# A transformer layer on one core: moving low halves to GpSimd and spreading the first rotations

## The chip, the cores and the metric

The kernel runs on one core of one Trainium2 chip. The metric is the device time of the launch in microseconds (us). Three runs of the kernel before gave 1268.00, 1267.03 and 1268.87 us, median 1268.0. The engines are TensorE (PE), VectorE (DVE), ScalarE (ACT), GpSimd (POOL) and SyncE (SP, which only issues DMAs here). Every engine takes its own instructions in the order in which they stand; semaphores are all that ties one engine to another.

## The reference, cut to what matters

```
x  : 8 sequences x 512 tokens x 256 channels, float32; 16 heads of 16 channels
q, k, v = split(x @ Wqkv); q, k rotated (rope)
scores over the last 128 tokens only; softmax; out = (weights @ v) @ Wout
x  = layernorm(x + out)
h  = silu(x @ w1.T * s1) * (x @ w2.T * s2)            # 256 -> 1024
h  = gelu(h @ h1.T * sh1); h = gelu(h @ h2.T * sh2)   # 1024 -> 1024, twice
x  = layernorm(x + h @ w3.T * s3)                     # 1024 -> 256
```

## The kernel before, in words

The 4096 tokens are eight blocks of 512. Float32 products are made from three passes of a rounded format: each operand is split into a high half (a rounded copy, mostly by ACT) and a low half (the operand less its high half, by DVE or POOL), and TensorE runs high x high, high x low and low x high.

The program runs in steps T. A block has 16 attention steps: four head groups of four heads, and in each four tiles of 128 queries. In step T, TensorE computes the scores of tile T (`scores`, lines 785 to 804), DVE merges two halves of them and takes the row minimum (`merge`, 1339), ACT takes the exponentials one step later (`exponentials`), DVE the reciprocal and POOL the product with it two steps later (`normalise`, 1718: the tile `prob`), TensorE transposes three steps later (`prob_transpose`, 806), DVE masks the transposed tile into `probT` (`masks`, 1358), and TensorE weighs the values (`weigh`, 817) four steps later. When a head group is weighed, ACT copies it as `head_hi` (`head_top`, 1103), DVE subtracts for `head_lo` (`head_low`, 1378), and SP moves both to `attT`.

Beside this each block has "misc" products in one shared PSUM bank: A and B (the first and second rotation halves of q and k, for each of two halves of the heads), V (two pairs of value tiles), P (output projection) and N (transposes for the feed-forward part). The tables `QK_A`, `QK_B`, `V_STEP` and so on at the top give the step of each, relative to the block. After A, DVE makes two products with cosine and sine (`rope_first`, 1316), after B two more (`rope_second`, 1322); POOL adds them (`rotate`, 1666), ACT copies `qk_hi`, POOL subtracts `qk_lo` (1673), SP stores both to memory and loads them back in another layout as `qk_s`.

The feed-forward part of block 0 (`piece`, 865) starts at step 24. From there TensorE has products of that part in every step. In steps 0 to 23, the ramp, it has attention alone, and where a step has no misc product it runs five dummy products (`warm`, 896; three in the steps listed in `TIGHT`). POOL also splits the first three weight slots (`ring_lo`, 1692) and the inputs of blocks 1 and 2 (`xT_lo`, 1681, in steps 1 and 17) in the ramp. The ramp's values of block 0 come another way: DVE rotates the first half of the heads in one piece (`first_rotate(0, half0)`, 1477), and SP and ACT each issue four DMAs (`move_whole`, 430) that bring the rows of the first head group to `qk_s`.

Of the kernel before, what the change touches and what calls it, by code (L numbers as in the profile page):

```python
# [7 lines left out]
ALU = mybir.AluOpType  # L8
# [6 lines left out]
P = 128  # L15
# [17 lines left out]
SLOT = 64  # L33
PARTS = 3 * HD
H8 = H // 2
NQK = 3
# [11 lines left out]

LOAD_2, SPLIT_2 = 16, 17
QK_LOAD = (13 - 16, 13 - 16, 3, 4)  # L50
# [6 lines left out]

TIGHT = (5, 7)

# [27 lines left out]
SLOT_COLS = 4 * 2 * P  # L87
SLOT_STEP = (-2, -1, 0, 2, 3, 4, 6, 8, 8, 10, 11, 12)
RAW_STEP = (7, 12, 17) + tuple(FFN_AT + (4 * j - 6) // 3 for j in range(NRING, SLOTS))
# [84 lines left out]


def ffn_block(T, step=0):

    return att_block(T, FFN_AT + step)


def misc_uses(T, early):

    uses = []
    for kind, steps in (("A", QK_A), ("B", QK_B), ("V", V_STEP), ("P", PROJ_STEP), ("N", TURN_STEP)):
        for n, step in enumerate(steps):
            b = (proj_block if kind == "P" else att_block)(T, step)
# [40 lines left out]
def build(nc, x, xT, wqkv, wout, wffn, wh2, w3, s1, s2, sh1, sh2, s3, cos, sin, lower, upper, bias, ident, out):  # L227
    x_v = x.rearrange("(b t p) d -> b p t d", b=NB, t=NT)
    out_v = out.rearrange("(b t p) d -> b p t d", b=NB, t=NT)
    with ExitStack() as ctx:  # L230
# [147 lines left out]
        qk_in = [sem(f"qk_in{i}") for i in range(NQK)]  # L378
        v_ready = sem("v_ready")
        score_done, copied, merged, low_ready = sem("score_done"), sem("copied"), sem("merged"), sem("low_ready")  # L380
        exp_done, probT_done, mask_done = sem("exp_done"), sem("probT_done"), sem("mask_done")
        head_done, head_read = sem("head_done"), sem("head_read")
        inv_ready, prob_ready = sem("inv_ready"), sem("prob_ready")
        head_hi_ready, att_in = sem("head_hi_ready"), [sem("att_in0"), sem("att_in1")]
        res_read = sem("res_read")
# [43 lines left out]

        def move_whole(eng, g, r):  # L430

            for j in range(2):
                at, lo = HALF * (GH * g + r + 2 * j), SLOT * r
                for qk in range(2):
                    eng.dma_start(qk_s[g][lo:lo + HD, qk, j].bitcast(F32),
                                  half0[64 * qk + at:64 * qk + at + HALF]).then_inc(qk_in[g], 16)

# [11 lines left out]
        def _(sp):  # L449
# [154 lines left out]

            sp.wait_ge(rope_sum, rotated(0, 0))
            move_whole(sp, 0, 0)
            sp.wait_ge(first_done, 6)
            sp.dma_start(xT_raw[:], xT[1]).then_inc(xT_in, 16)
            for r in range(2):
                move_whole(sp, 1, r)  # L610
            store_high(0, 1)
# [4 lines left out]
            for T in range(STEP_END):  # L616
                for hf in range(2):
                    b = att_block(T, QK_B[hf] + 3)
# [17 lines left out]
                for hg in range(NG):  # L636
                    b = att_block(T, QK_LOAD[hg])
                    if b is not None and (b > 0 or hg == 3):
                        load_qk(b, hg)
# [69 lines left out]
        def _(pe):  # L709
# [75 lines left out]
            def scores(T):  # L785

                b, s = divmod(T, STEPS)
                g, i = T // NT, s % NT
                src = qk_s[g % NQK]
                if i == 0:  # L790
                    pe.wait_ge(qk_in[g % NQK], qk_count(g))
                k0, n = max(i - 1, 0) * P, 2 * P if i else P
                for j in range(2):
                    for r in range(2):
                        if j == 0:
                            wait_count(pe, merged, 2 * (T - 1) + r + 1)
# [129 lines left out]
            def attention_step(T):  # L926

                scores(T)
                uses = misc_uses(T, True) + misc_uses(T, False)
                last = [use for use in uses if (use[0], use[2]) in RAMP_LAST]  # L930
                for use in uses:
                    if use not in last:
                        misc(*use)
                if not uses or T == FFN_AT - 1:
                    warm(ps_ffn[2], wq_hi[:, 0, 0:P], wq_hi[:, 1, 0:TB],
                         WARM_TIGHT if T in TIGHT else WARM_STEP)
                if T >= LAG_TURN:
# [130 lines left out]
        def _(act):  # L1068
# [34 lines left out]
            def head_top(b, hg):  # L1103

                g = NG * b + hg
                act.wait_ge(head_done, NT * (g + 1))
                wait_count(act, att_in[g % 2], 32 * (g // 2))
                act.activation(head_hi[g % 2][:, :], ps_head[:, :], ACT.Copy).then_inc(head_hi_ready, 1)

            def bx_top(b, kc):  # L1110
# [12 lines left out]
            def h0_top(b, m):  # L1123

                act.wait_ge(gate_ready, KH * b + m + 1)
                if b == 0:
                    act.wait_ge(qk_out, QK_STORES)
                    for g in range(WHOLE):
# [102 lines left out]
            for cols in (slice(0, 2 * D), slice(2 * D, 3 * D)):  # L1231
                act.activation(wq_hi[:, 1, cols], wq_f[:, 1, cols], ACT.Copy).then_inc(wattn_hi, 1)
            act.wait_ge(rope_sum, rotated(0, 0))
            move_whole(act, 0, 1)
            qk_top(0, 1)
# [5 lines left out]
            for T in range(STEP_END):  # L1241
# [36 lines left out]
                for hf in range(2):  # L1278
                    a = att_block(T, QK_B[hf] + 2)
                    if a is not None and a > 0:  # L1280
                        qk_top(a, hf)
# [32 lines left out]
        def _(dve):  # L1314
# [12 lines left out]
            def rotations(T):  # L1327

                for hf in range(2):
                    a = att_block(T, QK_A[hf] + 1)  # L1330
# [3 lines left out]
                    a = att_block(T, QK_B[hf] + 1)  # L1334
# [156 lines left out]

            first_rotate(0, half0)
            first_rotate(1, rope_p)
# [11 lines left out]
            for T in range(STEP_END):  # L1505
# [55 lines left out]
                if T == WO_STEP + 1:  # L1561
                    dve.wait_ge(wattn_hi, 4)
                    dve.tensor_tensor(wo_lo[:], wo_f[:], wo_hi[:].bitcast(F32), ALU.subtract).then_inc(wattn_split, 1)
                a = split_block(T)
# [99 lines left out]
        def _(pool):  # L1664
# [8 lines left out]
            def qk_bottom(b, hf):  # L1673
# [101 lines left out]
            for T in range(STEP_END):  # L1775
                f = (T - FFN_AT) % STEPS
                b = ffn_block(T, f)
                if LAG_NORM <= T < STEPS * NB + LAG_NORM:
                    normalise(T - LAG_NORM)
                for hf in range(2):  # L1780
                    a = att_block(T, QK_B[hf] + 1)
                    if a is not None and a > 0:
                        rotate(a, hf)
# [9 lines left out]
                for hf in range(2):  # L1793
                    a = att_block(T, QK_B[hf] + 2)
# [8 lines left out]
                if a is not None:  # L1803
                    x_bottom(a)
# [83 lines left out]
```

## Time and profile before

| what | value |
|---|---|
| median of three runs | 1268.0 us |
| profiled execution, its own time | 1267.81 us |
| its span | 1265.1 us |
| PE busy | 1240.1 us (98% of the span) |
| DVE, ACT, POOL busy | 812.4, 646.6, 515.0 us |
| feed-forward part of block 0 begins | 104.54 us |
| PE idle before 104.5 us | 12.3 us |

The span is what the profile shows of the program; some 2.7 us of the execution's time lie around it. PE idle before 104.5 us is the length of the first five stretches (104.5) less their busy time (17.69, 19.34, 18.04, 16.97 and 20.17). The dummy products count as busy. Half of the idle time of PE that the span holds (25.0) lies there, and 9.3 in its last 65 us.

### The profile page before, as it was taken

To read this page: it belongs to the slowest core of one execution; us is meant where nothing else is said; L and a number is where in the kernel's file an instruction comes from. 1 tells how busy PE (TensorE), PEld (TensorE's weight loads), DVE (VectorE), ACT (ScalarE), POOL (GpSimd) and SP (SyncE) were. 2 spreads that over 40 slices of the span, in tenths; PEclk is the share of its full clock that TensorE was granted. 3 is DMA by queue.
4 is the path that set the end of the run, shared out by engine and by line. 5 is a ranking of instruction groups with operands and counts; after the bars stand their busy time and mean duration, and the time that the engine had idled before them with its cause. 6 is when DMAs were issued, how large, how long until landed. Compare 5 with 4: busy or idle time off the path is not lost.

```text
span 1265.1 us, 21736 instructions
## 1 busy us (share of the span) xinstructions
PE 1240.1 (98%) x7246; PEld 999.1 (79%) x7246; DVE 812.4 (64%) x1508; ACT 646.6 (51%) x1858; POOL 515.0 (41%) x540
## 2 busy tenths in 40 slices
PE   9989999999999999999999999999999999999997
PEld 6566777778778778778777778888888888888886
DVE  6989767746856855865865852329667457557544
ACT  4767655644644644644644641456465274274332
POOL 4566423632642542542453661429554025014201
PEclk9999999999999999999999999999999999999999
DMA  6784897886886787687689967897885765674521
GB/s 164 213 236 118 258 334 266 226 286 205 225 278 206 226 269 222 205 257 252 196 230 322 346 237 269 292 340 279 319 327 188 242 214 179 210 258 166 175 92 50
DMA packets 110382, 296.49 MB, mean 234 GB/s; under 512 B 13376, under 2 KB 22208, under 8 KB 110144
## 3 DMA queue, kind: packets, MB, share of 16 engines
q1 hardware_dynamic: 110032, 294.46, 72.5%
q8 instruction: 58, 0.95, 0.3%
q10 hardware_dynamic: 240, 0.66, 0.2%
q14 instruction: 52, 0.43, 0.1%
HBM read 205.93 MB, written 80.22 MB: 226 GB/s over the span
## 4 chain that ended last, share of the span: by engine, by line
PE 90%; DMA 3%; DVE 2%; POOL 2%; SPq 1%; issue 1%; ACT 0%; ACTq 0%; DVEq 0%; POOLq 0%
PE bank L892 39%; PE bank L1047 24%; PE bank L981 7%; PE bank L814 5%; PE bank L802 4%; PE bank L827 4%; PE bank L719 3%; PE bank L739 2%; PE bank L728 1%; DMA ring_raw<-in_wffn 1%; PE bank L899 1%; DMA xT_raw<-in_xT 1%; DMA ring_lo<-w_lo_d 0%; PE bank L782 0%; PE bank L1022 0%
## 5 line engine op out<-in xcount | busy, mean ns | idle before, releaser
L1047 PE MATMUL bank<-op_hi,wc 128*128 128x512 f32 x880 | 281.3, 390 | 0.0
L1722 POOL TENSOR_TENSOR prob<-prob,inv 128x512 f32<-128x512 f32 x128 | 133.2, 1042 | 219.6 <-DVE inv L1376 219.6
L892 PE MATMUL bank<-h_hi,ring_hi 128*128 128x512 f32 x512 | 206.2, 403 | 2.3 <-DVE ring_lo L1445 2.0
L892 PE MATMUL bank<-h_hi,ring_lo 128*128 128x512 f32 x512 | 200.2, 391 | 0.0
L892 PE MATMUL bank<-h_lo,ring_hi 128*128 128x512 f32 x512 | 199.5, 390 | 0.0
L1098 ACT ACTIVATE prob<-merged_s,low 128x128 f32<-128x128 f32 x512 | 198.5, 398 | 0.0
L1047 PEld LDWEIGHTS bank<-op_hi,wc 128*128 128x128 f32 x880 | 165.4, 188 | 33.4
L1047 PE MATMUL bank<-op_lo,wc 128*128 128x512 f32 x440 | 171.9, 391 | 0.0
L1088 ACT ACTIVATE merged_s<-bank 128x256 f32<-128x256 f32 x192 | 63.2, 381 | 197.1 <-PE bank L802 197.1
L1454 DVE TENSOR_TENSOR op_lo<-r,op_hi 128x512 fp32r<-128x512 f32 x112 | 96.8, 868 | 48.7 <-ACT op_hi L1179 48.5
L1352 DVE COPY_PREDICATED merged_s<-take_s,bank 128x256 f32<-128x256 uint8 x192 | 73.9, 440 | 75.9 <-ACT merged_s L1088 75.5
L892 PEld LDWEIGHTS bank<-h_hi,ring_hi 128*128 128x128 f32 x512 | 96.3, 188 | 21.2 <-DVE ring_lo L1445 2.5
L892 PEld LDWEIGHTS bank<-h_hi,ring_lo 128*128 128x128 f32 x512 | 96.0, 188 | 21.0
L892 PEld LDWEIGHTS bank<-h_lo,ring_hi 128*128 128x128 f32 x512 | 96.4, 188 | 17.7
L1689 POOL TENSOR_TENSOR h_lo<-h_s,h_hi 128x512 fp32r<-128x512 f32 x64 | 82.4, 1297 | 67.8 <-ACT h_hi L1131 67.7
L1179 ACT ACTIVATE op_hi<-r 128x512 fp32r<-128x512 f32 x112 | 67.6, 619 | 80.4 <-PE bank L1047 77.5
L892 PE MATMUL bank<-bx_hi,ring_hi 128*128 128x512 f32 x256 | 103.8, 406 | 0.5 <-DVE bx_lo L1417 0.4
L1366 DVE COPY_PREDICATED probT<-lower_s,bank 128x512 f32<-128x512 uint8 x128 | 94.0, 734 | 15.5 <-PE bank L814 14.6
L1098 ACT ACTIVATION_READ_ACCUMULATOR prob<-merged_s,low 128x1 f32 x512 | 100.9, 197 | 0.0
L892 PE MATMUL bank<-bx_hi,ring_lo 128*128 128x512 f32 x256 | 100.0, 391 | 0.0
L892 PE MATMUL bank<-bx_lo,ring_hi 128*128 128x512 f32 x256 | 99.7, 389 | 0.0
L1705 POOL TENSOR_SCALAR vareps<-cmeanvar 128x2 f32<-128x2 f32 x16 | 5.7, 354 | 225.9 <-DVE cmeanvar L1403 225.8
(143 smaller groups left out, 2565.7 us busy)
## 6 DMA issues: line engine op xcount, KB each, us to landing
ring_hi<-w_hi_d SPq DMA_DIRECT2D x84, 512.0 KB, 5.7
ring_lo<-w_lo_d SPq DMA_DIRECT2D x84, 512.0 KB, 7.1
wc<-wc_d SPq DMA_DIRECT2D x84, 512.0 KB, 3.5
qk_s<-qk_d SPq DMA_DIRECT2D x120, 192.0 KB, 7.1
h_d<-h_s SPq DMA_DIRECT2D x64, 256.0 KB, 5.6
r<-h_d SPq DMA_DIRECT2D x64, 256.0 KB, 6.2
qk_d<-qk_hi SPq DMA_DIRECT2D x28, 512.0 KB, 6.1
wc_d<-wc SPq DMA_DIRECT2D x28, 512.0 KB, 5.0
```

Of the source, the lines that this page charges most:

```text
L814: mm = pe.transpose(ps_probT[:, c * P:(c + 1) * P], prob[T % NPROB][:, c, :], ident_s[:, :])
L892: mm = pe.matmul(acc[:, :], w, a, start=(first and n == 0), stop=(last and n == 2))
L981: mm = pe.matmul(ps_y[b % 2][t // 2][:, (t % 2) * D:(t % 2 + 1) * D], a, w, start=(u % KH == 0 and t % 2 == 0 and n == 0), stop=(u % KH == ...
L1047: mm = pe.matmul(ps_tile[m][:, :], wt, a, start=(o in OPENS and kk == 0 and n == 0), stop=(kk == QK - 1 and n == 2), skip_group_check=True)
L1088: act.activation(merged_s[T % 2][:, r::2, :], ps_score[r][:, :].rearrange("p (h n) -> p h n", h=2)[:, :, P:2 * P], ACT.Copy).then_inc(copi ...
L1098: a = act.activation(prob[T % NPROB][:, c, :], merged_s[T % 2][:, c, :], ACT.Exp, bias=low[T % 2][:, c:c + 1], scale=-1.0, accum_out=total ...
L1179: act.activation(op_hi[O % NOP][:, kk, :], source[o][:, kk, :], ACT.Copy).then_inc(op_high, 1)
L1352: dve.copy_predicated(dst, take_s[:].unsqueeze(1).broadcast_to([P, 2, P]), src).then_inc(merged, 1)
L1366: op = dve.copy_predicated(probT[i][:, :, 0:P], lower_s[:].unsqueeze(1).broadcast_to([P, GH, P]), turned)
L1454: dve.tensor_tensor(op_lo[O % NOP][:, kk, :], source[o][:, kk, :], op_hi[O % NOP][:, kk, :].bitcast(F32), ALU.subtract).then_inc(op_split, 1)
L1689: pool.tensor_tensor(h0_lo[:, m, :], h0_s[m % 2][:], h0_hi[:, m, :].bitcast(F32), ALU.subtract).then_inc(h0_split, 1)
L1722: pool.tensor_tensor(p[:], p[:], inv[T % 2][:].unsqueeze(2).broadcast_to([P, GH, P]), ALU.mult).then_inc(prob_ready, 1)
```

## The change: what it does

- The first rotation of block 0 is done in two halves of 256 tokens, and each half is moved by its own DMAs: eight on each of the queues of SP and ACT in place of four. The scores of step 2 wait for the second half.
- A and B of the first half of the heads of block 1, and all that follows from them, stand one step earlier (`qk_block`). `TIGHT` names step 6 in place of 5 and 7.
- `head_lo` of block 0's second and third head groups and `wo_lo` (the low half of the output weights) are made by POOL. As POOL doesn't read PSUM here, ACT makes a second copy of the head group into `head_lo`, and POOL subtracts in place.
- The split of block 2's input is at step 18 (17 before); TensorE's V product of it stands last in step 19, and that step also gets five dummy products.
- The load of weight slot 7 stands one step earlier in each block from the second on.

```
-LOAD_2, SPLIT_2 = 16, 17
+LOAD_2, SPLIT_2 = 16, 18
-TIGHT = (5, 7)
+TIGHT = (6,)
-SLOT_STEP = (-2, -1, 0, 2, 3, 4, 6, 8, 8, 10, 11, 12)
+SLOT_STEP = (-2, -1, 0, 2, 3, 4, 6, 7, 8, 10, 11, 12)
+POOL_HEADS = (1, 2)
+def qk_block(T, step, hf):
+    if hf == 0 and att_block(T + 1, step) == 1:
+        return 1
+    b = att_block(T, step)
+    return b if (b, hf) != (1, 0) else None
...
-            sp.wait_ge(rope_sum, rotated(0, 0))
-            move_whole(sp, 0, 0)
+            for half in range(2):
+                sp.wait_ge(first_half, half + 1)
+                move_whole(sp, 0, 0, HALVES[half], (qk_in[0], second_in)[half])
...
+                if T == 2:
+                    pe.wait_ge(second_in, 16 * MOVES)
...
-                last = [use for use in uses if (use[0], use[2]) in RAMP_LAST]
+                last = [use for use in uses if (use[0], use[2]) in RAMP_LAST or use == ("V", 2, 0)]
...
-                if not uses or T == FFN_AT - 1:
+                if not uses or T in (SPLIT_2 + 1, FFN_AT - 1):
...
                 act.activation(head_hi[g % 2][:, :], ps_head[:, :], ACT.Copy).then_inc(head_hi_ready, 1)
+                if g in POOL_HEADS:
+                    act.activation(head_lo[g % 2][:, :].bitcast(F32), ps_head[:, :], ACT.Copy).then_inc(head_copied, 1)
...
-            first_rotate(0, half0)
+            for half in range(2):
+                tok = HALVES[half]
...
+                dve.tensor_tensor(half0[:, 1, tok], rope_p[:, 1, tok], rope_q[:, 1, tok], ALU.add).then_inc(first_half, 1)
...
-                    if a is not None:
+                    if a is not None and NG * a + hg not in POOL_HEADS:
                         head_low(a, hg)
...
+            def head_low(g):
+                pool.wait_ge(head_copied, POOL_HEADS.index(g) + 1)
+                pool.wait_ge(head_read, g)
+                pool.tensor_tensor(head_lo[g % 2][:, :], head_lo[g % 2][:, :].bitcast(F32), head_hi[g % 2][:, :].bitcast(F32),
+                                   ALU.subtract).then_inc(head_read, 1)
+            def wo_bottom():
+                pool.wait_ge(wattn_hi, 4)
+                pool.tensor_tensor(wo_lo[:], wo_f[:], wo_hi[:].bitcast(F32), ALU.subtract).then_inc(wattn_split, 1)
...
+                for g in POOL_HEADS:
+                    if T == HEAD_STEP[g]:
+                        head_low(g)
+                if T == WO_STEP + 1:
+                    wo_bottom()
```

On POOL, steps 8 to 11 stand so in the kernel before (`prob0`, `prob1`, `prob2` are the three buffers that `normalise` goes through; the first row is that of step 8, the score tile 6):

```order
L1722 TENSOR_TENSOR prob0_101<-prob0_101,inv0_112 128x512
L1695 TENSOR_TENSOR ring_lo0_68<-ring_raw0_67,ring_hi0_66 128x1024
L1722 TENSOR_TENSOR prob1_102<-prob1_102,inv1_113 128x512
L1670 TENSOR_TENSOR rope_p_90<-rope_p_90,rope_q_91 128x512
L1671 TENSOR_TENSOR rope_p_90<-rope_p_90,rope_q_91 128x512
L1722 TENSOR_TENSOR prob2_103<-prob2_103,inv0_112 128x512
L1679 TENSOR_TENSOR qk_lo_93<-rope_p_90,qk_hi_92 128x1024
L1722 TENSOR_TENSOR prob0_101<-prob0_101,inv1_113 128x512
```

And so in the changed kernel, from the new `wo_lo` in step 7 to the new `head_lo` in step 11 and the tile after it:

```order
L1720 TENSOR_TENSOR wo_lo_121<-wo_f_128,wo_hi_120 128x512
L1763 TENSOR_TENSOR prob0_101<-prob0_101,inv0_112 128x512
L1699 TENSOR_TENSOR rope_p_90<-rope_p_90,rope_q_91 128x512
L1700 TENSOR_TENSOR rope_p_90<-rope_p_90,rope_q_91 128x512
L1736 TENSOR_TENSOR ring_lo0_68<-ring_raw0_67,ring_hi0_66 128x1024
L1763 TENSOR_TENSOR prob1_102<-prob1_102,inv1_113 128x512
L1708 TENSOR_TENSOR qk_lo_93<-rope_p_90,qk_hi_92 128x1024
L1763 TENSOR_TENSOR prob2_103<-prob2_103,inv0_112 128x512
L1763 TENSOR_TENSOR prob0_101<-prob0_101,inv1_113 128x512
L1714 TENSOR_TENSOR head_lo1_117<-head_lo1_117,head_hi1_115 128x512
L1763 TENSOR_TENSOR prob1_102<-prob1_102,inv0_112 128x512
```

The two additions of `rotate` (`rope_p`) have moved ahead of `ring_lo0` and of tile 7 (`prob1`), and `qk_lo` ahead of tile 8 (`prob2`); `wo_lo` and `head_lo1` are new.

On POOL, steps 15 to 19 of the kernel before, from the rotation of the second half of the heads of block 1 to tile 17 (`prob2`, last row):

```order
L1670 TENSOR_TENSOR rope_p_90<-rope_p_90,rope_q_91 128x512
L1671 TENSOR_TENSOR rope_p_90<-rope_p_90,rope_q_91 128x512
L1722 TENSOR_TENSOR prob2_103<-prob2_103,inv0_112 128x512
L1679 TENSOR_TENSOR qk_lo_93<-rope_p_90,qk_hi_92 128x1024
L1722 TENSOR_TENSOR prob0_101<-prob0_101,inv1_113 128x512
L1684 TENSOR_TENSOR xT_lo_89<-xT_raw_88,xT_hi_87 128x1024
L1722 TENSOR_TENSOR prob1_102<-prob1_102,inv0_112 128x512
L1695 TENSOR_TENSOR ring_lo2_74<-ring_raw2_73,ring_hi2_72 128x1024
L1722 TENSOR_TENSOR prob2_103<-prob2_103,inv1_113 128x512
```

The same stretch of the changed kernel:

```order
L1699 TENSOR_TENSOR rope_p_90<-rope_p_90,rope_q_91 128x512
L1700 TENSOR_TENSOR rope_p_90<-rope_p_90,rope_q_91 128x512
L1714 TENSOR_TENSOR head_lo0_116<-head_lo0_116,head_hi0_114 128x512
L1763 TENSOR_TENSOR prob2_103<-prob2_103,inv0_112 128x512
L1708 TENSOR_TENSOR qk_lo_93<-rope_p_90,qk_hi_92 128x1024
L1763 TENSOR_TENSOR prob0_101<-prob0_101,inv1_113 128x512
L1763 TENSOR_TENSOR prob1_102<-prob1_102,inv0_112 128x512
L1725 TENSOR_TENSOR xT_lo_89<-xT_raw_88,xT_hi_87 128x1024
L1736 TENSOR_TENSOR ring_lo2_74<-ring_raw2_73,ring_hi2_72 128x1024
L1763 TENSOR_TENSOR prob2_103<-prob2_103,inv1_113 128x512
```

`head_lo0` now stands between the rotation and tile 14 (first `prob2`), and `xT_lo` behind tile 16 (`prob1`), right ahead of `ring_lo2`.

## Rows read from the trace of the kernel before

**Rows 1.** Busy time by stretch of the span: microseconds, engines, PE clock, DMA share.

```profile
60.00:80.00 20.00, 16.97 (x126) 10.64 (x125) 18.57 (x41) 15.46 (x62) 13.54 (x10) 1.00 0.90 268
80.00:104.50 24.50, 20.17 (x160) 14.97 (x159) 20.22 (x49) 14.41 (x60) 13.13 (x20) 0.93 0.58 145
...
250.00:600.00 350.00, 350.00 (x2186) 275.92 (x2185) 225.51 (x470) 178.92 (x645) 144.23 (x150) 1.00 0.78 238
```

**Rows 2.** DVE in order of time: start, us, line, work [idle before <- releaser].

```profile
10.21 0.69 DVE L1483 TENSOR_TENSOR rope_p<-bank,cos_s 128x512 f32<-128x512 f32 x1 [0.86 <-PE bank L719]
...
45.75 0.72 DVE L1347 TENSOR_TENSOR merged_s<-bank,bias_s 128x256 f32<-128x256 f32 x2
...
48.44 0.76 DVE L1352 COPY_PREDICATED merged_s<-take_s,bank 128x256 f32<-128x256 uint8 x2
...
57.44 0.69 DVE L1382 TENSOR_TENSOR head_lo<-bank,head_hi 128x512 fp32r<-128x512 f32 x1
...
59.49 0.72 DVE L1366 COPY_PREDICATED probT<-lower_s,bank 128x512 f32<-128x512 uint8 x1
...
78.06 0.69 DVE L1440 CAST xT_hi<-xT_raw 128x1024 fp32r<-128x1024 f32 x1 [1.05 <-DMA xT_raw<-in_xT]
...
89.85 0.75 DVE L1352 COPY_PREDICATED merged_s<-take_s,bank 128x256 f32<-128x256 uint8 x2
```

**Rows 3.** POOL in order of time.

```profile
45.91 1.04 POOL L1722 TENSOR_TENSOR prob<-prob,inv 128x512 f32<-128x512 f32 x1 [4.19 <-DVE inv L1376]
46.91 2.40 POOL L1695 TENSOR_TENSOR ring_lo<-ring_raw,ring_hi 128x1024 fp32r<-128x1024 f32 x1
49.25 1.05 POOL L1722 TENSOR_TENSOR prob<-prob,inv 128x512 f32<-128x512 f32 x1
51.20 1.28 POOL L1670 TENSOR_TENSOR rope_p<-rope_p,rope_q 128x512 f32<-128x512 f32 x1 [0.89 <-DVE rope_p L1325]
...
54.89 2.39 POOL L1679 TENSOR_TENSOR qk_lo<-rope_p,qk_hi 128x1024 fp32r<-128x1024 f32 x1 [0.17 <-ACT qk_hi L1081]
...
70.17 1.27 POOL L1670 TENSOR_TENSOR rope_p<-rope_p,rope_q 128x512 f32<-128x512 f32 x1 [1.54 <-DVE rope_p L1325]
...
78.83 2.37 POOL L1684 TENSOR_TENSOR xT_lo<-xT_raw,xT_hi 128x1024 fp32r<-128x1024 f32 x1 [1.58 <-DVE xT_hi L1440]
...
84.47 1.04 POOL L1722 TENSOR_TENSOR prob<-prob,inv 128x512 f32<-128x512 f32 x1
```

**Rows 4.** PE in order of time: dummies, scores, transposes, values, feed-forward.

```profile
15.55 3.36 PE L899 MATMUL bank<-wq_hi 128*128 128x512 f32 x14
19.51 0.71 PE L802 MATMUL bank<-qk_s 16*128 16x128 f32 x8 [0.59 <-DMA qk_s<-half]
...
43.07 0.44 PE L802 MATMUL bank<-qk_s 48*128 48x128 f32 x4 [0.23 <-DMA qk_s<-qk_d]
...
52.53 0.63 PE L814 MATMUL bank<-ident_s,prob 128*128 128x128 f32 x4 [0.91 <-DVE probT L1368]
...
55.35 0.60 PE L814 MATMUL bank<-ident_s,prob 128*128 128x128 f32 x4
...
58.54 0.60 PE L814 MATMUL bank<-ident_s,prob 128*128 128x128 f32 x4
...
81.35 0.36 PE L728 MATMUL bank<-wq_hi,xT_hi 128*128 128x256 f32 x1 [1.28 <-POOL xT_lo L1684]
...
86.09 0.66 PE L814 MATMUL bank<-ident_s,prob 128*128 128x128 f32 x4
...
104.54 0.50 PE L892 MATMUL bank<-bx_hi,ring_hi 128*128 128x512 f32 x1 [0.45 <-DVE bx_lo L1417]
```

**Rows 5.** DMA issues of the first moves, on the queues of SP and ACT.

```profile
14.05 3.09 SPq L435 DMA_DIRECT2D qk_s<-half  x4
```

**Rows 6.** The same view of the ACT queue: its four moves.

```profile
14.05 3.45 ACTq L435 DMA_DIRECT2D qk_s<-half  x4
```

**Rows 7.** Busy time by stretch, as rows 1, at a drop of the PE clock.

```profile
82.00:83.00 1.00, 1.00 (x7) 1.00 (x6) 0.89 (x2) 0.17 (x2) 1.00 (x2) 0.53 0.08 33
```

More of the change, by code:

```diff
@@ L185, in misc_uses @@
         for n, step in enumerate(steps):
-            b = (proj_block if kind == "P" else att_block)(T, step)
+            b = qk_block(T, step, n) if kind in "AB" else (proj_block if kind == "P" else att_block)(T, step)
             if b is not None and (b > 0 or step >= 0) and ((kind, n) in EARLY and (kind, b) != ("P", NB - 1)) == early:
@@ L379, in build @@
         v_ready = sem("v_ready")
+        first_half, second_in = sem("first_half"), sem("second_in")
         score_done, copied, merged, low_ready = sem("score_done"), sem("copied"), sem("merged"), sem("low_ready")
@@ L383, in build @@
         inv_ready, prob_ready = sem("inv_ready"), sem("prob_ready")
+        head_copied = sem("head_copied")
         head_hi_ready, att_in = sem("head_hi_ready"), [sem("att_in0"), sem("att_in1")]
@@ L428, in rotated, with move_whole @@
             return 2 * b + hf + 1
-        def move_whole(eng, g, r):
+        def move_whole(eng, g, r, tok, landed):
             for j in range(2):
@@ L434, in move_whole @@
                 for qk in range(2):
-                    eng.dma_start(qk_s[g][lo:lo + HD, qk, j].bitcast(F32),
-                                  half0[64 * qk + at:64 * qk + at + HALF]).then_inc(qk_in[g], 16)
+                    eng.dma_start(qk_s[g][lo:lo + HD, qk, j, tok].bitcast(F32),
+                                  half0[64 * qk + at:64 * qk + at + HALF, :, tok]).then_inc(landed, 16)
         def misc_bank(kind, b, n):
@@ L609, in _ @@
             for r in range(2):
-                move_whole(sp, 1, r)
+                move_whole(sp, 1, r, slice(0, TB), qk_in[1])
             store_high(0, 1)
@@ L617, in _ @@
                 for hf in range(2):
-                    b = att_block(T, QK_B[hf] + 3)
+                    b = qk_block(T, QK_B[hf] + 3, hf)
                     if b is not None and b > 0:
@@ L636, in _ @@
                 for hg in range(NG):
-                    b = att_block(T, QK_LOAD[hg])
+                    b = qk_block(T, QK_LOAD[hg], hg // 2)
                     if b is not None and (b > 0 or hg == 3):
@@ L1127, in h0_top @@
                     act.wait_ge(qk_out, QK_STORES)
+                    act.wait_ge(second_in, 16 * MOVES)
                     for g in range(WHOLE):
@@ L1232, in _ @@
                 act.activation(wq_hi[:, 1, cols], wq_f[:, 1, cols], ACT.Copy).then_inc(wattn_hi, 1)
-            act.wait_ge(rope_sum, rotated(0, 0))
-            move_whole(act, 0, 1)
+            for half in range(2):
+                act.wait_ge(first_half, half + 1)
+                move_whole(act, 0, 1, HALVES[half], (qk_in[0], second_in)[half])
             qk_top(0, 1)
@@ L1278, in _ @@
                 for hf in range(2):
-                    a = att_block(T, QK_B[hf] + 2)
+                    a = qk_block(T, QK_B[hf] + 2, hf)
                     if a is not None and a > 0:
@@ L1329, in rotations @@
                 for hf in range(2):
-                    a = att_block(T, QK_A[hf] + 1)
+                    a = qk_block(T, QK_A[hf] + 1, hf)
                     if a is not None and a > 0:
@@ L1333, in rotations @@
                         rope_first(a, hf, ps_misc)
-                    a = att_block(T, QK_B[hf] + 1)
+                    a = qk_block(T, QK_B[hf] + 1, hf)
                     if a is not None and a > 0:
@@ L1490, in first_rotate @@
                 dve.tensor_tensor(dst[:, 1, :], rope_p[:, 1, :], rope_q[:, 1, :], ALU.add).then_inc(rope_sum, 1)
-            first_rotate(0, half0)
+            for half in range(2):
+                tok = HALVES[half]
+                dve.wait_ge(first_done, 1)
+                dve.tensor_tensor(rope_p[:, 0, tok], ps_first["A", 0][:, tok], cos_s[:, tok], ALU.mult)
+                dve.tensor_tensor(rope_q[:, 1, tok], ps_first["A", 0][:, tok], sin_s[:, tok], ALU.mult)
+                dve.wait_ge(first_done, 2)
+                dve.tensor_tensor(rope_q[:, 0, tok], ps_first["B", 0][:, tok], sin_s[:, tok], ALU.mult)
+                dve.tensor_tensor(rope_p[:, 1, tok], ps_first["B", 0][:, tok], cos_s[:, tok], ALU.mult).then_inc(rope_read, 1)
+                dve.wait_ge(rope_read, half + 1)
+                dve.tensor_tensor(half0[:, 0, tok], rope_p[:, 0, tok], rope_q[:, 0, tok], ALU.subtract)
+                dve.tensor_tensor(half0[:, 1, tok], rope_p[:, 1, tok], rope_q[:, 1, tok], ALU.add).then_inc(first_half, 1)
+            dve.wait_ge(first_half, 2)
+            dve.nop(nofuse=True).then_inc(rope_sum, 1)
             first_rotate(1, rope_p)
@@ L1560, in _ @@
                         weight_bottom(j)
-                if T == WO_STEP + 1:
-                    dve.wait_ge(wattn_hi, 4)
-                    dve.tensor_tensor(wo_lo[:], wo_f[:], wo_hi[:].bitcast(F32), ALU.subtract).then_inc(wattn_split, 1)
                 a = split_block(T)
@@ L1779, in _ @@
                     normalise(T - LAG_NORM)
+                if T == SPLIT_2:
+                    x_bottom(2)
                 for hf in range(2):
-                    a = att_block(T, QK_B[hf] + 1)
+                    a = qk_block(T, QK_B[hf] + 1, hf)
                     if a is not None and a > 0:
@@ L1793, in _ @@
                 for hf in range(2):
-                    a = att_block(T, QK_B[hf] + 2)
+                    a = qk_block(T, QK_B[hf] + 2, hf)
                     if a is not None and a > 0:
                         qk_bottom(a, hf)
+                for g in POOL_HEADS:
[3 more added lines that the diff above has]
+                    wo_bottom()
                 for j in range(NRING):
@@ L1802, in _ @@
                 a = split_block(T)
-                if a is not None:
+                if a is not None and a > 2:
                     x_bottom(a)
```

## The prediction

> **What bounds the kernel now.** The first view to read is the busy time by stretch, since one share for the whole span hides where PE waits. From 250 to 600 us PE is busy for all of 350.00 us: nothing that the change does to DVE, POOL or ACT there can move the end, and the earlier load of slot 7 lies wholly under it. In the ramp it is otherwise: from 60 to 80 us PE is busy for 16.97 of 20 us (dummy products among them), DVE for 18.57, ACT for 15.46 and POOL for 13.54 [rows 1]. So the ramp goes at about DVE's pace, and the question is when the feed-forward part, at 104.54 us before [rows 4], can begin; what comes behind it keeps its length. The second view is each engine in order of time, with what ended its waits: PE's transposes at 52.53 waited 0.91 us for DVE's mask, and its V product at 81.35 waited 1.28 us for POOL's xT_lo [rows 4]. DVE is thus the engine to relieve. But POOL has less to spare than its share says: between tile 6 at 45.91 and tile 7 at 49.25 stands ring_lo of 2.40 us, then a rotation of two additions of some 1.28, then qk_lo of 2.39 [rows 3].
>
> **The change part by part.** Times below are of the profiled execution (1267.81 us, 0.2 under the median of 1268.0); a shift of the start of the feed-forward part is a shift of the end.
>
> *First moves.* DVE begins the rotation at 10.21 and the queues begin to move at 14.05: 3.84 us for six operations of 512 columns [rows 2, 5]. Two of 256 columns take 0.72 us together [rows 2], so a half needs about 6 x 0.36 = 2.2 us and its moves can begin at 12.4, 1.6 earlier. PE gets only part of it: fourteen dummy products run from 15.55 for 3.36 us, to 18.9, ahead of the first scores at 19.51 [rows 4]. Gain here: 0.6 to 0.7. The price is four more issues on each queue, at 3.09 / 4 = 0.77 us on SP [rows 5] and 3.45 / 4 = 0.86 on ACT [rows 6]. What a half-size issue costs no row shows; between nothing and the whole 0.77 I take the whole, as the row is of the same 16 partitions. SP is then done with the second half at 12.4 + 8 x 0.77 = 18.5 against 17.1, so all that is queued behind (the load of block 1's input, the second group's moves, the stores and the load of the third group) is up to 1.4 later. PE's scores of step 8 at 43.07 already waited 0.23 us for that load [rows 4]: they come at 43.1 to 44.3, and I take 44.2.
>
> *A and B of block 1 a step earlier, `wo_lo` away.* Before, DVE merged step 8 at 45.75 [rows 2], late because of rope_first, head_lo and wo_lo. Without two of these it could merge about 1.2 + 0.6 = 1.8 earlier (products of 512 columns with an operand in PSUM go at 0.6 each in a row; the one shown is 0.69 [rows 2]), but the scores of 44.2 allow only 44.7: gain 1.0. Now rope_second stands in step 8, and POOL's rotation waits for it. In step 9 of the kernel before, from the merge at 48.44 to the rotation at 51.20 were 2.76 us [rows 2, 3]; so the rotation begins at 44.7 + 2.76 = 47.5. In the new order ring_lo and tile 7 stand behind it: 47.5 + 2 x 1.25 + 2.35 = 52.3, and tile 7 is made at 53.35, where before it was begun at 49.25 [rows 3]. PE's transposes of step 10 come at 53.4 in place of 52.53: the gain of 1.0 has become a loss of 0.9. Then qk_lo and tile 8: 53.35 + 2.35 + 1.05 = 56.7, where the transposes before were at 55.35 [rows 4]: a loss of 1.4.
>
> *Head groups 2 and 3.* DVE loses two subtractions of 0.6 (0.69 shown at 57.44 [rows 2]); POOL gains two. POOL's price for one, with two operands of 128x512, is that of rope_p, 1.28 [rows 3]; as bounds, 1.04 (tile `prob`, one operand broadcast [rows 3]) and half of ring_lo's 2.40, that is 1.20. The same 1.28 holds for wo_lo, which falls into POOL's idle time of 4.19 us ahead of tile 6 [rows 3] and is free. ACT's second copy is of the kind of its first; DVE's 0.69 on the same bank is my estimate for it, and up to 0.7 later is then the exponentials' start behind it in steps 11 and 15. In step 11 POOL must wait for PE's last values, two ACT copies, and only then subtract ahead of tile 10. The steps from the transposes at 55.35 to those at 58.54 [rows 4] go without a wait of PE, 3.19 us; from 56.75 they bring the next to 59.95, and with 0.6 for them DVE masks at 60.5 against 59.49 [rows 2]: one us late. Behind that the loss stays until step 15, where DVE saves its second head_lo. The rotation of the other half of the heads begins at 70.17 + 1.0 = 71.2.
>
> *Steps 15 to 20.* From there POOL has no gap to give: rotation 2.5, head_lo 1.28, tile 14 1.04, qk_lo 2.35, tile 15 1.04, together 8.2, to 79.4. Transposes, two masks and the split by DVE (0.60, 2 x 0.6, 0.69 [rows 2, 4]) follow at 79.4 + 2.5 = 81.9; xT_lo 2.37 and ring_lo 2.35 [rows 3] end at 86.6, and tile 17 begins there; before it began at 84.47 [rows 3]. So the transposes of step 20 come at 87.75 against 86.09 [rows 4], 1.65 late. That xT is split a step later does take its 1.05 us of waiting from DVE [rows 2], and V last in step 19 takes the wait of 1.28 from the transposes, but tile 17 now ends last. Of the 1.65, V's second pair no longer waits for its bank (0.3 by my estimate), and DVE's merge of step 21 at 89.85 [rows 2] had followed its own masks, not the scores: 1.1 late there, and the residual behind it had a wait of about 0.3 to give. The feed-forward part begins at 105.3, 0.8 late. The earlier slot loads give back 0 to 0.2, as PE hardly waits in the feed-forward part. Sum: 1267.81 + 0.7 = 1268.5.
>
> At PE's clock a rule and a row have to be weighed. The row shows a granted clock of 0.53 between 82 and 83 us, that is mostly 1.2 in place of 2.4 GHz [rows 7], right behind the wait of 1.28 us at 81.35 [rows 4]; and 0.93 over 80 to 104.5 [rows 1]. The sum above has no such drop, neither the old one nor a new. The Trainium skill, page "TensorE: Matmul & The Clock Gate", section "Part 1: The HAM clock gate (the "warmup" mystery)", says that the throttled state is the default and activity releases it, so that a PE left idle falls back. By that rule the new waits can bring drops of their own, and this is the third case below.
>
> **The rivals.** *POOL takes over* is the forecast: 1268.5, with 1266.8 to 1270.2 as its own range. Half of the width is the scores of step 8 (43.1 to 44.3), half the costs on POOL (1.04 to 1.28, three times) and what of the loss of 1.0 to 1.6 the steps 20 to 23 absorb.
>
> *DVE stays the bound and POOL keeps up.* For it: POOL's 13.54 of 20 us [rows 1]. Then step 10 keeps its 1.0, head_lo adds 0.6 twice, and the 1.05 of waiting for xT goes: 3.2 at most, less what POOL's ring_lo still delays in step 20 (0.5): 1267.8 - 2.7 = 1265.1. Against it: the order of the rows in steps 8 and 18.
>
> *PE's clock falls again* (the side of slower). In step 10 PE's scores follow DVE's merge of step 9 (49.4 by the sums above); with them and five dummy products it is done at about 51.4 and waits to 53.4, 2.0 us, longer than the 1.28 behind which it fell before; a second such wait, 1.8 us, comes in step 17. A drop cost (1 - 0.93) x 24.5 = 1.7 us of PE's time [rows 1]. It decides where five dummy products at half speed make PE later than POOL in step 11 or 18: about 1.7 to 2.0 each, so 1268.5 + 2.8 = 1271.3 for one and a half. Against it: the old drop came after two waits close together, and most waits in the ramp bring none.
>
> *The halves arrive no sooner* (the moves don't do what they are for): 0.7 lost at the head, but step 8 waits for the third group's load anyway, so it is inside the forecast's range.
>
> **How the numbers follow.** POOL takes over 0.56, DVE stays the bound 0.20, the clock falls 0.24. About 0.2%, 2.5 us, is what a measurement can tell from no change. Faster by more is half of the DVE case and 0.03 of the forecast's: 0.13. Slower by more (from 1270.5) is 0.7 of the clock case and 0.05 of the forecast's: 0.22. Within: 0.65. The range of 8 in 10 reaches from the DVE case, 1265.0, to a little past the clock case, 1271.6.
>
> **What would show it.** In the changed profile, POOL's ring_lo of the first slot should end near 52 and PE's transposes of step 10 wait for `prob` on POOL, no longer for DVE's mask; the first scores should begin near 18.8, those of step 8 after a wait for the load from memory; POOL should be busy without a gap from 71 to 80 us; the feed-forward part should begin near 105. If PE's waits in steps 10 to 20 still name DVE and the part begins before 103, POOL kept up and I am wrong; if PEclk shows two drops before 90 us, the clock case holds.

## The result, and the profile after

The changed kernel took 1270.55 us (median of ten runs, 1269.17 to 1273.67), the kernel before 1267.62 us on the same chip: ratio 1.0021, 95% interval 1.0012 to 1.0030, that is 1.5 to 3.8 us slower. The profiled execution took 1269.26 us with a span of 1267.5 us. The forecast was 1268.5 us, the range 1265.0 to 1271.6: the time lies in the range, but the loss is 2.7 us by the ratio where 0.7 was summed.

The first view is again the busy time by stretch of the changed kernel: microseconds, busy time of PE, weight loads, DVE, ACT and POOL, granted PE clock, DMA share, GB/s.

```profile
60.00:80.00 20.00, 17.30 (x123) 11.23 (x122) 18.39 (x40) 16.06 (x67) 15.61 (x12) 1.00 0.96 265
80.00:104.50 24.50, 19.87 (x170) 14.66 (x170) 18.92 (x45) 13.83 (x58) 14.01 (x21) 1.00 0.75 172
...
250.00:600.00 350.00, 350.00 (x2188) 275.95 (x2187) 223.64 (x464) 177.14 (x638) 144.57 (x148) 1.00 0.79 240
```

From 250 to 600 us PE is still busy throughout, so everything lies in the ramp. Against [rows 1] POOL has gone from 13.54 to 15.61 us of the 20, DVE only from 18.57 to 18.39. The clock is 1.00 in both ramp stretches.

PE in order of time, the rows that answer to [rows 4]: start, us, line, work, and in brackets the idle time before and what ended it.

```profile
18.86 0.71 PE L818 MATMUL bank<-qk_s 16*128 16x128 f32 x8
...
45.00 0.44 PE L818 MATMUL bank<-qk_s 48*128 48x128 f32 x4 [1.35 <-DMA qk_s<-qk_d]
...
54.16 0.65 PE L830 MATMUL bank<-ident_s,prob 128*128 128x128 f32 x4 [1.62 <-POOL prob L1763]
...
57.50 0.66 PE L830 MATMUL bank<-ident_s,prob 128*128 128x128 f32 x4 [0.33 <-POOL prob L1763]
...
60.73 0.60 PE L830 MATMUL bank<-ident_s,prob 128*128 128x128 f32 x4
...
85.67 0.35 PE L742 MATMUL bank<-wq_hi,xT_hi 128*128 128x256 f32 x1 [1.06 <-POOL xT_lo L1725]
...
88.93 0.66 PE L830 MATMUL bank<-ident_s,prob 128*128 128x128 f32 x4 [1.24 <-POOL prob L1763]
...
93.87 0.35 PE L753 MATMUL bank<-wo_hi,attT_hi 128*128 128x256 f32 x1 [1.25 <-DMA attT_lo<-head_lo]
...
107.22 0.50 PE L908 MATMUL bank<-bx_hi,ring_hi 128*128 128x512 f32 x1 [0.45 <-DVE bx_lo L1437]
```

The first scores come at 18.86 (before 19.51), but the transposes of steps 10, 11 and 20 now wait for POOL, and the feed-forward part begins at 107.22 in place of 104.54: 2.68 us late, where the span is 2.4 longer. The wait at 93.87, of the output projection for a move of the last head group, is new.

POOL in the same form, the rows that answer to [rows 3]:

```profile
43.11 1.28 POOL L1720 TENSOR_TENSOR wo_lo<-wo_f,wo_hi 128x512 fp32r<-128x512 f32 x1
45.20 1.04 POOL L1763 TENSOR_TENSOR prob<-prob,inv 128x512 f32<-128x512 f32 x1 [0.81 <-DVE inv L1396]
48.23 1.29 POOL L1699 TENSOR_TENSOR rope_p<-rope_p,rope_q 128x512 f32<-128x512 f32 x1 [1.99 <-DVE rope_p L1345]
49.47 1.28 POOL L1700 TENSOR_TENSOR rope_p<-rope_p,rope_q 128x512 f32<-128x512 f32 x1
50.71 2.40 POOL L1736 TENSOR_TENSOR ring_lo<-ring_raw,ring_hi 128x1024 fp32r<-128x1024 f32 x1
53.06 1.05 POOL L1763 TENSOR_TENSOR prob<-prob,inv 128x512 f32<-128x512 f32 x1
...
60.17 1.29 POOL L1714 TENSOR_TENSOR head_lo<-head_lo,head_hi 128x512 fp32r<-128x512 f32 x1 [1.73 <-ACT head_lo L1126]
...
72.17 1.30 POOL L1699 TENSOR_TENSOR rope_p<-rope_p,rope_q 128x512 f32<-128x512 f32 x1 [1.55 <-DVE rope_p L1345]
...
83.15 2.38 POOL L1725 TENSOR_TENSOR xT_lo<-xT_raw,xT_hi 128x1024 fp32r<-128x1024 f32 x1 [1.84 <-DVE xT_hi L1460]
85.48 2.40 POOL L1736 TENSOR_TENSOR ring_lo<-ring_raw,ring_hi 128x1024 fp32r<-128x1024 f32 x1
87.83 2.05 POOL L1763 TENSOR_TENSOR prob<-prob,inv 128x512 f32<-128x512 f32 x2
```

Tile 7 is made at 53.06, behind the rotation and `ring_lo`; before it was begun at 49.25. Tile 17 (87.83) stands behind `xT_lo` and the third `ring_lo`.

The DMA queue of SP shows where the wait at 93.87 comes from: issues in order, with the time each took.

```profile
12.49 6.00 SPq L448 DMA_DIRECT2D qk_s<-half  x8
18.53 0.67 SPq L622 DMA_DIRECT2D xT_raw<-in_xT  x1
...
87.91 0.33 SPq L554 DMA_DIRECT2D w_hi_d<-ring_hi  x1
88.28 0.43 SPq L555 DMA_DIRECT2D w_lo_d<-ring_lo  x1
88.75 0.79 SPq L533 DMA_DIRECT2D attT_hi<-head_hi  x1
89.59 1.21 SPq L533 DMA_DIRECT2D attT_lo<-head_lo  x1
```

SP's order has the store of the third weight slot ahead of the moves of the last head group. The store needs the third `ring_lo`, which ended at 85.48 + 2.40 = 87.88; so the moves went out at 88.75, some 2.8 us after DVE had finished the `head_lo` that they carry (85.30 + 0.69 = 85.99), and landed too late for the projection. In the kernel before the same stores stood ahead too, but the same `ring_lo` was done by 84.52 and both stores were out by 85.64, before `head_lo` was made at 87.18: the moves went out at 87.21, and the projection began at 91.15 without a wait.

### The profile page after: what moved, and what is told of

It reads as the page before. It is cut to its first block, busy times and chain, and to the rows that moved or that the text cites. A ratio compares the mean times of both kernels' runs of the same rounds, so it can differ in the third digit from the quotient of the medians.

```text
span 1267.5 us, 21770 instructions
## 1 busy us (share of the span) xinstructions
PE 1239.1 (98%) x7253; PEld 998.9 (79%) x7253; DVE 812.5 (64%) x1511; ACT 647.8 (51%) x1860; POOL 518.7 (41%) x543
## 4 chain that ended last, share of the span: by engine, by line
PE 87%; DMA 2%; POOL 1%; SPq 1%; DVE 1%; issue 1%; ACT 0%; DVEq 0%; POOLq 0%; ACTq 0%
PE bank L908 39%; PE bank L1063 24%; PE bank L997 7%; PE bank L830 5%; PE bank L843 3%; PE bank L818 3%; PE bank L733 2%; PE bank L753 2%; DMA ring_raw<-in_wffn 1%; PE bank L742 1%; DMA attT_lo<-head_lo 1%; PE bank L796 0%; PE bank L1038 0%; SPq L494 0%; DVE ring_lo L1465 0%
```

## The experiments

My theory after the result: the loss is made on POOL's order in steps 8 to 11 and 18 to 20, not by the amount of work given to POOL. Rivals: the extra work on POOL and ACT itself; the first moves in halves, which delay the load that step 8 waits for; the later split of block 2's input. Each ratio below is to the kernel before, run on the same chip, with its 95% interval.

**The low halves back on DVE** (no second copy by ACT):

```
-POOL_HEADS = (1, 2)
+POOL_HEADS = ()
...
+                if T == WO_STEP + 1:
+                    dve.wait_ge(wattn_hi, 4)
+                    dve.tensor_tensor(wo_lo[:], wo_f[:], wo_hi[:].bitcast(F32), ALU.subtract).then_inc(wattn_split, 1)
...
-                if T == WO_STEP + 1:
-                    wo_bottom()
```

> The changed kernel with the three low halves back on DVE and without ACT's second copies; all else as changed. Feed-forward part begins at 107.2 us in the changed kernel, 104.5 before. Theory POOL's queue: what costs is the order on POOL around ring_lo and xT_lo and, behind it, SP's store of slot 2 ahead of the last head move. Without the lows POOL is 1.3 us shorter between 72 and 89 us and DVE 0.6 longer twice, so the part begins at about 106, 1.3 earlier than in the changed kernel, still 1.4 later than before. Rival, the lows themselves: the whole 2.7 goes, 104.5.

Measured: 1270.22 us, ratio 1.0021 (1.0011 to 1.0030), the same as the changed kernel. In its profile the feed-forward part begins at 107.22 too. Neither number that was expected for it held. The low halves on POOL neither cost nor give anything that can be measured; the two intervals would hide up to some 1.7 us.

**A and B of block 1 back in steps 6 and 8:**

```
-    if hf == 0 and att_block(T + 1, step) == 1:
-        return 1
-    b = att_block(T, step)
-    return b if (b, hf) != (1, 0) else None
+    return att_block(T, step)
...
-TIGHT = (6,)
+TIGHT = (5, 7)
```

> The changed kernel with A and B of block 1 back in steps 6 and 8 (and three dummy products in steps 5 and 7). Theory POOL's queue: ring_lo of slot 0 and tile 7 stand ahead of the rotation again, tile 7 comes at about 49.5 us in place of 53.1, and the part begins at about 104.9, 2.3 earlier than in the changed kernel. Rival, the first moves: the load that step 8 waits for stays late (45.0 us), so the part begins no earlier than 106.5.

Measured: 1267.19 us, ratio 0.9994 (0.9985 to 1.0004): the whole loss is gone. POOL's order in steps 8 to 11 is again that of before. The start of the feed-forward part in its one profile, 106.95, doesn't show this, since PE's clock fell in that execution (below); here the runs decide.

**The first rotation and its moves in one piece:**

```
-            for half in range(2):
-                sp.wait_ge(first_half, half + 1)
-                move_whole(sp, 0, 0, HALVES[half], (qk_in[0], second_in)[half])
+            sp.wait_ge(rope_sum, rotated(0, 0))
+            move_whole(sp, 0, 0, slice(0, TB), qk_in[0])
...
```

ACT's moves are put back in the same way, and DVE's first rotation is one piece.

> The changed kernel with the first rotation and its moves in one piece again. Rival, the first moves (eight issues more delay the load for step 8 by 1.4 us, PE waits 1.35 us there): scores of step 8 at about 43.5, the part at about 106, 1.2 earlier than in the changed kernel. Theory POOL's queue: DVE can't merge step 8 before 45.2 anyhow, so the part begins within 0.4 us of the changed kernel's 107.2; the first scores are 0.65 later.

Measured: 1270.99 us, ratio 1.0031 (1.0018 to 1.0044). The moves in halves are not the loss. In its profile step 8's scores come at 43.93 without a wait for the load, and the kernel was no faster for that; the waits for POOL's tiles (4.2 us in all) and of the projection (1.8 us) remain.

**Block 2's input split in step 17 as before**, V ahead of the transposes, no dummies in step 19:

```
-LOAD_2, SPLIT_2 = 16, 18
+LOAD_2, SPLIT_2 = 16, 17
...
```

> The changed kernel with block 2's input split at step 17 again, V early in step 19 and no dummy products there. Theory POOL's queue: DVE waits for the input's load at step 17 (about 1 to 1.5 us), POOL's xT_lo stands ahead of tile 16 again, and tile 17 still comes behind both; the part begins 0.5 to 1 later than 107.2, and PE's clock may fall as before near 85 us. Rival, the later split itself pushes ring_lo of slot 2 and so the heads: the part begins about 1.5 earlier, at 105.7.

Measured: 1268.25 us, ratio 0.9997 (0.9983 to 1.0012). I had expected this to be slower; it takes about 3 us off the changed kernel. In its profile the third `ring_lo` begins at 83.77, 1.7 us earlier than in the changed kernel, PE's transposes of step 20 come at 87.21 in place of 88.93, and the feed-forward part begins at 105.53, near the 105.7 of the rival. The whole 1.7 us is there at step 20: the later split had pushed back POOL's chain up to tile 17. The wait in the queue is hardly touched, since the head moves still go out behind the stores, at 87.27, and the projection still waits 0.9 us in place of 1.25.

**The store of the third slot behind the moves of the last head group** on SP, nothing else:

```
-                    if T == RAW_STEP[j] + 2:
+                    if T == RAW_STEP[j] + 2 and j != 2:
...
+                if T == RAW_STEP[2] + 2:
+                    store_weights(2)
```

> The changed kernel with SP's store of weight slot 2 behind the move of the last head group, in step 19. Theory POOL's queue with SP behind it: the move is issued at about 86 in place of 88.8 us, P's wait of 1.25 + 0.45 us for attT goes, and the part begins at about 105.7, 1.5 earlier. If that wait only uncovers DVE's masks, the gain is under 0.5.

Measured: 1268.88 us, ratio 1.0005 (0.9994 to 1.0015), about 2 us less than the changed kernel, where the two intervals allow 0.3 to 3.8. SP's queue in its profile:

```profile
84.80 0.49 SPq L533 DMA_DIRECT2D attT_hi<-head_hi  x1
85.33 0.60 SPq L533 DMA_DIRECT2D attT_lo<-head_lo  x1
86.69 0.54 SPq L554 DMA_DIRECT2D w_hi_d<-ring_hi  x1
```

And PE there: the transposes of step 20, the projection and the start of the feed-forward part.

```profile
87.71 0.66 PE L832 MATMUL bank<-ident_s,prob 128*128 128x128 f32 x4 [1.23 <-POOL prob L1765]
...
91.33 0.38 PE L755 MATMUL bank<-wo_hi,attT_hi 128*128 128x256 f32 x1
...
105.12 0.51 PE L910 MATMUL bank<-bx_hi,ring_hi 128*128 128x512 f32 x1 [0.45 <-DVE bx_lo L1439]
```

The moves go out at 84.80, 2.9 us ahead of the transposes at 87.71; in the changed kernel they went out 0.2 ahead of the same transposes (88.75 and 88.93). The projection begins without a wait. From those transposes to the feed-forward part it is 17.4 us in place of 18.3. So the wait in the queue is a real part of the loss, 0.9 us of it by this profile. The other 1.2 us by which the part begins earlier here are there already at step 20, and before it at step 8, whose scores came at 43.63 in this execution and at 45.00 in the other; they are not the work of the swap.

**The first and the third ring slot moved on POOL**, first each alone, then both. The diff is that of the first; `RAW_STEP` gives the step of a slot's `ring_lo`; (5, 12, 17) takes the first out of step 8's way, (7, 12, 18) puts the third behind tile 17, and its store behind the head moves; (5, 12, 18) does both.

```
-RAW_STEP = (7, 12, 17) + ...
+RAW_STEP = (5, 12, 17) + ...
```

> The changed kernel with the split of weight slot 0 two steps earlier, in POOL's idle time ahead of tile 5. Theory POOL's queue: tile 7 comes at about 50.8 in place of 53.1, PE's waits of 1.62 and 0.33 us for prob in steps 10 and 11 go, and the part begins 1.5 to 2 earlier, at about 105.5. Rival, DVE is the bound there all the same: within 0.5 of 107.2.

> The changed kernel with the split and store of weight slot 2 one step later (behind tile 17 and the last head move). Theory POOL's queue: tile 17 comes at about 85.5 in place of 87.8, PE's wait of 1.24 us for it and P's 1.7 for attT go, and the part begins about 2.3 earlier, at 104.9. Rival, DVE is the bound: under 1.

> Both moves of the slots' splits together. Theory POOL's queue: the gains add up to about 3.5 to 4.5 us, the part begins at 103 to 103.7, earlier than before (104.5), and the whole is 1 to 1.5 us faster than the kernel before. Rival, DVE is the bound: not under 104.5.

Measured: first slot early 1267.40 us, ratio 0.9999 (0.9987 to 1.0012); third slot late 1268.35 us, ratio 1.0002 (0.9992 to 1.0013); both 1265.47 us, ratio 0.9978 (0.9968 to 0.9989). Each place takes 2.4 to 2.8 us off the changed kernel, and both together 5.4 (1.0021 less 0.9978, of 1267): within intervals of some 2 us either way the two places add. With both the kernel is 2.8 us faster than the one before, where 1 to 1.5 was expected. The start of the feed-forward part in the profiles is a poorer guide: 105.49 with the first slot early, as expected, but 107.39 with the third slot late (104.9 expected) and 104.42 with both (103 to 103.7). In both of these PE's clock fell twice, and the profile with the third slot late is of the longest of its ten runs, 1273.04 us; even so its step 20 and its projection begin without a wait. POOL with both moved:

```profile
40.63 2.40 POOL L1736 TENSOR_TENSOR ring_lo<-ring_raw,ring_hi 128x1024 fp32r<-128x1024 f32 x1 [2.25 <-ACT ring_hi L1165]
...
49.75 1.28 POOL L1700 TENSOR_TENSOR rope_p<-rope_p,rope_q 128x512 f32<-128x512 f32 x1
50.99 1.04 POOL L1763 TENSOR_TENSOR prob<-prob,inv 128x512 f32<-128x512 f32 x1
...
84.77 1.04 POOL L1763 TENSOR_TENSOR prob<-prob,inv 128x512 f32<-128x512 f32 x1
85.94 2.38 POOL L1736 TENSOR_TENSOR ring_lo<-ring_raw,ring_hi 128x1024 fp32r<-128x1024 f32 x1
```

PE in the same profile:

```profile
45.29 0.44 PE L818 MATMUL bank<-qk_s 48*128 48x128 f32 x4 [1.75 <-DMA qk_s<-qk_d]
...
53.45 0.60 PE L830 MATMUL bank<-ident_s,prob 128*128 128x128 f32 x4
...
75.65 0.66 PE L830 MATMUL bank<-ident_s,prob 128*128 128x128 f32 x4 [1.63 <-POOL prob L1763]
...
86.93 0.65 PE L830 MATMUL bank<-ident_s,prob 128*128 128x128 f32 x4
...
104.42 0.50 PE L908 MATMUL bank<-bx_hi,ring_hi 128*128 128x512 f32 x1 [0.45 <-DVE bx_lo L1437]
```

The first `ring_lo` now runs in a gap of POOL, and tile 7 follows the rotation directly at 50.99, 2.1 us earlier than in the changed kernel. Though step 8's load comes even later here (45.29), the transposes of step 10 come at 53.45 without a wait, and those of step 20 at 86.93 without a wait.

**What of the faster kernel is due to what.** Four more kernels show whether the slots alone do it, and which part of the change is needed. They ran on another chip than the one with both slots moved, so what is compared is each one's ratio to the kernel before. The first is the kernel before with `RAW_STEP` (5, 12, 18); the others are the one with both slots moved, with one part undone each, by the edits shown above.

> The kernel before, with only the steps of the first and the third ring slot of the ramp changed: (5, 12, 18) in place of (7, 12, 17), as in e8. Theory: in the kernel before PE's transposes wait for DVE's masks, not for POOL's tiles, so POOL's freed stretches give little: 0 to 1 us faster (1266.5 to 1267.6). Rival: the slots alone are what made e8 faster, and the change under study is worth nothing: 2 to 3.5 us faster (near 1264.5).

Measured: 1267.27 us, ratio 1.0001 (0.9989 to 1.0012). The slots alone give nothing in the kernel before: there PE waited mostly for DVE. So the change does bring a gain, and it shows only once POOL is cleared.

> e8 with the low halves of the second and third head group and of the output weights back on DVE (no second copy by ACT). Theory: with the slots moved POOL has room, so POOL's part of the low halves pays now: this kernel is 1 to 1.8 us slower than e8, near 1266.5 to 1267.5. Rival: as in e1, where they stand makes no difference: within 0.7 us of e8.

Measured: 1265.39 us, ratio 0.9975 (0.9965 to 0.9985), as fast as with the low halves on POOL (0.9978). The rival held: I had thought that they would pay as soon as POOL has room. PE's waits in its ramp, longest sums first (engine, line, waited for: us, times, longest):

```profile
PE bank L830 <- DVE probT L1388: 1.8, 3, 1.2
PE bank L818 <- DMA qk_s<-qk_d: 1.8, 2, 1.0
PE bank L742 <- POOL xT_lo L1728: 1.6, 2, 1.3
...
PE bank L830 <- POOL prob L1766: 0.2, 1, 0.2
```

The same view of the kernel with both slots moved and the low halves on POOL:

```profile
PE bank L830 <- POOL prob L1763: 1.6, 1, 1.6
...
PE bank L830 <- DVE probT L1388: 0.6, 2, 0.4
```

And of the changed kernel:

```profile
PE bank L830 <- POOL prob L1763: 4.7, 5, 1.6
```

Moving the slots takes the wait for POOL's tiles from 4.7 to 1.6 us. Taking the low halves off POOL as well takes it to 0.2, but the wait for DVE's masks of line 1388 grows from 0.6 to 1.8: the 1.4 us that POOL is spared DVE then pays with 1.2.

> e8 with the two pieces of block 1's heads back in steps 6 and 8, as in the kernel before. Theory: the early pieces were harmful only since they brought POOL's rotation ahead of the ring slot; with the slot in step 5 they do no harm, and this kernel is 0 to 1 us slower than e8 (1265.5 to 1266.5). Rival: the early pieces are a loss whatever POOL does, since step 8 waits for its load anyway: 1 us or more faster than e8 (1264.5 or less).

Measured: 1266.55 us, ratio 0.9985 (0.9974 to 0.9996).

> e8 with the second input tile split in step 17 and V ahead of the transposes, as in the kernel before. Theory: the later split saves DVE a wait of about 1 us for its load, so this kernel is 0.7 to 1.2 us slower than e8 (1266.2 to 1266.7). Rival, from e4: an earlier split brings xT_lo and the last ring slot forward on POOL, so it is within 0.5 us of e8 or up to 1.5 us faster (1264 to 1266).

Measured: 1266.34 us, ratio 0.9984 (0.9974 to 0.9994). Both of these are some 0.8 us slower than with the part in, as expected for the first and at the near end for the second; but their intervals overlap that of the full version (0.9968 to 0.9989), so neither the earlier A and B nor the later split is shown to pay. No single part of these three carries the gain of about 2.8 us. What all three kernels still have beyond the kernel before with the slots moved is the first rotation in halves and the load of slot 7, and two of the three parts each. Neither the halves nor the load of slot 7 was tried alone with the slots moved, so which part makes the gain stays open.

## Why the prediction was right or wrong

**The time.** 1270.55 us lies in the range of 1265.0 to 1271.6, but past the forecast case's own range, which ended at 1270.2, and a loss of over 2.5 us had been given 0.22, only 0.05 of it by way of POOL. The direction and the cause were foreseen and the size was not; that the range held is in part luck, for its upper end was set by the clock case, which the profile does not show.

**The bound.** Right for this pair: the feed-forward part began 2.68 us late and the span is 2.4 longer, and nothing came from 250 to 600 us. That what comes behind the start keeps its length holds only roughly: in the fourteen profiles of this case the span less the start is 1159.1 to 1163.8 us (1160.6 before, 1160.3 changed). So the start in a single profile is no price, and the repeated times decide.

**First moves.** Right in the gain: first scores at 18.86, "18.9" said. Right in the price: eight issues in 6.00 us, 0.75 each, against 3.09 / 4 = 0.77 for twice the size [rows 5], and SP done with the second half at 18.5 as summed. Undersized in what follows: the scores of step 8 were taken at 44.2 and came at 45.00, past the upper end of 44.3. In the nine profiles with the first moves in halves and the earlier A and B they came at 43.63 to 46.06 (mean 44.8), so 44.2 was too low by about 0.6 and the range far too narrow. The load itself is issued at 34.36 in place of 32.66, 1.7 us later where up to 1.4 was allowed, and one load's place in one trace was read as if it were fixed.

**A and B a step earlier.** Right in the mechanism, nearly to the row: merge of step 8 at 45.47 (44.7 plus the 0.8 above), rotation at 48.23 (47.5), `ring_lo` done at 53.1 ("near 52" plus the same), transposes of step 10 waiting 1.62 us for POOL's `prob` at 54.16 (53.4), step 11 at 57.50. Undoing this part, or taking the first slot out of its way, removed the loss.

**Head groups 2 and 3, `wo_lo`.** Right in the prices: 1.28 to 1.31 on POOL, `wo_lo` free in POOL's gap. DVE's mask of step 12 came at 61.47, 60.5 was said: the same lateness of step 8 carried on. Wrong in weight: the text gave them a term of their own in the delay, and returning them to DVE changed nothing (1.0021 in both).

**Steps 15 to 20.** Right: POOL runs without a gap from 72.17 to 81.3, tile 17 at 87.83 against 86.6, transposes of step 20 at 88.93 against 87.75; both 1.2 late, 0.8 of it from step 8.

**From step 20 to the feed-forward part**, the one step whose mechanism was missed. The prediction let the 1.65 of step 20 shrink to 0.8, through slack in the merge of step 21 and the residual. Instead 2.84 us late at step 20 stayed 2.68 at the feed-forward part, because the projection waited 1.25 us for the head moves. The slack itself was there: with the store behind the moves the stretch is 17.4 us, against 18.45 in the kernel before and 18.3 in the changed one. I had counted POOL's `ring_lo` of the third slot only for tile 17 and not for SP: the store that follows from it stands ahead of the head moves in SP's order. The experiment that only swaps the two took about 2 us off by its runs, 0.9 by its profile. The start was summed 0.8 late and came 2.68 late, 1.9 more. Of this 1.2 is there at step 20, 0.8 of it from step 8's load and 0.4 gathered on the way, without a cause that these rows name; the other 0.7 is the slack that this wait used up.

**The rivals.** "DVE stays the bound" is out: five waits on POOL's `prob`, 4.7 us, where the kernel before had none. "PE's clock falls again" is out for the profiled execution: 1.00 in all of the ramp, though PE waited 1.62 us at 54.16. "The halves arrive no sooner" is out by 18.86. The drop of [rows 7] is gone as well, so the profile of before paid for one that the profile of after did not; the runs' ratio, 2.7 us, is close to the shift of 2.68 all the same. Every run has its mean granted clock on record, and this speaks against the clock for the runs too: it averages 0.9963 over the ten of the changed kernel, and 0.9961 to 0.9964 over the 93 of the kernel before that the experiments were compared with. It could have mattered: of the 35 of these on one chip, the 22 with a mean clock of at least 0.997 took 1267.2 us (median), the other 13 1269.2.

## What to carry to other kernels

When work moves to an engine with free time, look at its order before its share. Here two additions that came ahead of a long split put the whole length of that split, 2.4 us, between them and the next tile, and moving the split into an earlier gap took it out again, while giving back the low halves themselves changed nothing. Follow each moved result to its store too: here a store that waited for its data held up the transfers behind it on SP's queue, and the critical one was 2.8 us late for a reason that no engine's row shows. Two such places each hid the gain of the change; undo such places one at a time and then together, before a change is given up.

## What the runs showed of the hardware that was not expected

A move of half the size took as long to issue: 0.75 us each on SP's queue (6.00 for eight) against 0.77 (3.09 for four) [rows 5], and 0.80 on ACT's (6.36 for eight) against 0.86 [rows 6]:

```profile
12.49 6.36 ACTq L448 DMA_DIRECT2D qk_s<-half  x8
```

PE's clock in the ramp differed between executions of nearly the same program. From 40 to 60 us it was 1.00 in the changed kernel, but 0.83 in the kernel with A and B late:

```profile
40.00:60.00 20.00, 17.80 (x120) 12.15 (x117) 16.27 (x37) 13.87 (x54) 13.35 (x10) 0.83 0.65 171
```

There it was 0.50 from 45 to 51 us, the lower of its two levels, 1.2 in place of 2.4 GHz.

With both slots moved it was 0.91:

```profile
40.00:60.00 20.00, 17.95 (x130) 12.30 (x126) 17.77 (x39) 15.20 (x61) 14.75 (x11) 0.91 0.81 204
```

In these two PE had waited 2.20 and 1.75 us for step 8's load; in the changed kernel 1.35. But the kernel with the low halves on DVE waited 2.23 there and kept 1.00, and the one with the moves in one piece did not wait there and had 0.91, so the length of that wait alone does not decide. The Trainium skill, page "TensorE: Matmul & The Clock Gate", section "Part 1: The HAM clock gate (the "warmup" mystery)", says that activity releases the throttle and idling brings it back; the drops behind waits lie on that side, and the wait without a drop shows that one wait is too little to forecast by.
